# Tokens and x prepared before the last stage, instead of in it

### What does this kernel compute?

```python
xn = _layernorm(x, axis=-1)                       # x: (4, 2048, 256)
# attention: q, k, v from xn, 16 heads of 16
probs = softmax(einsum('bqhd,bkhd->bhqk', q * SCALE, k))
att = einsum('bhqk,bkhd->bqhd', probs, v).reshape(b, s, d) @ Wo.T + bo
# experts: mask from the routing, then
h = gelu(xg @ w1 + b1);  out = h @ w2 + b2        # added up over the experts of a token
z = xn + outs
ffn = (z - mu) / sqrt(var + LN_EPS) * gamma + beta
return x + att + ffn
```

### What does the change do?

`norm` stores the normalised tokens to DRAM, and no longer keeps the statistics. In `attend`, GpSimd handles a half block of tokens in every two heads: in one it rounds the half of `tok_all` into a buffer and leaves the remainder in `tok_all`; SyncE stores the rounded half, then loads a half block of x into the same buffer; in the next head GpSimd adds beta and bo to it, and SyncE stores that. The attention result has one buffer for two. `finish` loads the rounded tokens, the remainders, the normalised tokens and the shifted x, and the VectorE and ScalarE work for them is gone; the raw weights have buffers of their own.

```diff
 # norm, SyncE
+            def store(blk, u):
+                sp.wait_ge(xn_done, blk + 3)
+                sp.dma_start(t["xn_dram"][ds(blk, 1)].rearrange("n p s -> (n p) s"),
+                             xn[u][:, :, :].rearrange("p t d -> p (t d)")).then_inc(xn_stored[u], 16)
...
 # attend, GpSimd
+            def split_half(k):
+                tok = t["tok_all"][:, :, :].rearrange("p n (c s) -> p (n c) s", c=KC)[:, ds(k, 1)].rearrange("p n s -> p (n s)")
+                wait_apart(pool, prepared_out, k * 32 + 16, t["passed"][2])
+                pool.tensor_copy(staged[:, :], tok).then_inc(halved, 1)
+                wait_apart(pool, halved, k + 1, t["passed"][2])
+                pool.tensor_tensor(tok.bitcast(F32R), tok, staged[:, :].bitcast(F32), ALU.subtract).then_inc(prepared, 1)
+
+            def move_half(k):
+                by_tile = staged[:, :].bitcast(F32).rearrange("p (t d) -> p t d", d=D)
+                pool.wait_ge(x_in, (k + 1) * 16)
+                pool.tensor_tensor(by_tile, by_tile, shift_bc[:, :].unsqueeze(1).broadcast_to([P, BLK // D, D]),
+                                   ALU.add).then_inc(prepared, 1)
...
                     copy_v(g + 2, (r + 2) % R)
+                if half is not None:
+                    (split_half if r % 2 == 1 else move_half)(half)
                 if bit is not None:
                     try_bit(bit, last)
...
 # attend, SyncE
+            def put_split(k):
+                sp.wait_ge(prepared, k * 2 + 1)
+                sp.dma_start(t["tok_hi_dram"][ds(k, 1)].rearrange("n p s -> (n p) s"), staged[:, :].bitcast(F32)).then_inc(prepared_out, 16)
+                sp.wait_ge(prepared_out, k * 32 + 32)
+                sp.dma_start(staged[:, :].bitcast(F32).rearrange("p (t d) -> p t d", d=D),
+                             t["x"].rearrange("(n t p) d -> n p t d", p=P, t=BLK // D)[ds(k, 1)].rearrange("n p t d -> (n p) t d")).then_inc(x_in, 16)
+
+            def put_moved(k):
+                sp.wait_ge(prepared, k * 2 + 2)
+                sp.dma_start(t["moved_dram"][ds(k, 1)].rearrange("n p s -> (n p) s"), staged[:, :].bitcast(F32)).then_inc(prepared_out, 16)
...
             put_shift(0, 0)
+            for k in range(2):
+                put_split(k)
+                put_moved(k)
...
                     feed(g + 3, (r + 3) % 2, LOWER, fed_low)
+                if half is not None:
+                    (put_split if r % 2 == 1 else put_moved)(half)
...
 # finish, SyncE
-                sp.dma_start(x_in[:, :, :], t["x_blocks"][ds(blk, 1)].rearrange("n p t d -> (n p) t d")).then_inc(loaded, 16)
+                sp.dma_start(z[:, :, :].rearrange("p t d -> p (t d)"), t["xn_dram"][ds(blk, 1)].rearrange("n p s -> (n p) s")).then_inc(loaded, 16)
+                sp.dma_start(x_in[:, :, :].rearrange("p (n t) d -> p n (t d)", n=KC),
+                             t["moved_dram"][ds(blk * KC, KC)].rearrange("n p s -> p n s")).then_inc(loaded, 16)
+
+            def halves(blk, u):
+                sp.dma_start(xn_hi[u][:, :].bitcast(F32).rearrange("p (n s) -> p n s", n=KC),
+                             t["tok_hi_dram"][ds(blk * KC, KC)].rearrange("n p s -> p n s")).then_inc(xn_in[u], 16)
+                sp.dma_start(xn_lo[u][:, :].bitcast(F32), t["tok_all"][:, ds(blk, 1), :].rearrange("p n s -> p (n s)")).then_inc(xn_in[u], 16)
...
+            for u in range(2):
+                halves(u, u)
             w1_rows = t["w1"].rearrange("(c p) n -> p c n", p=P)
...
                 if not first:
+                    if following:
+                        sp.wait_ge(hidden, blk * EP)
+                        halves(blk + 1, 1 - u)
                     sp.wait_ge(num_split, blk)
...
 # finish, VectorE: renormalise, shift_x and split_xn are gone, on ScalarE round_xn
-                        shift_x(blk - 1)
-                    if following and e == AHEAD + 2:
-                        split_xn(blk + 1, 1 - u)
-                    if e == EP - 1:
-                        renormalise(blk)
```

More of the change, by code:

```diff
@@ L58 @@
 PART = 256
+HALVES = NBLK * KC
 class Chain:
@@ L109, in build @@
         mask_b = nc.dram_tensor("mask_b", [B * E, S], BF16).ap()
+        xn_dram = nc.dram_tensor("xn_dram", [NBLK, P, TPB * D], F32).ap()
+        moved_dram = nc.dram_tensor("moved_dram", [HALVES, P, BLK], F32).ap()
+        tok_hi_dram = nc.dram_tensor("tok_hi_dram", [HALVES, P, BLK], F32).ap()
         inverse_dram = nc.dram_tensor("inverse_dram", [HEADS * BPS, PARTS, BLK], BF16).ap()
@@ L119, in build @@
         warm = sb("warm", [P, 1])
-        stats_all = sb("stats_all", [P, TILES, 2])
         minus_half = sb("minus_half", [P, TPB])
@@ L165, in norm @@
     vg_ps = ps("vg_ps", [P, TPB, BLK])
-    logits, v_all, tok_all, stats = t["logits"], t["v_all"], t["tok_all"], t["stats_all"]
+    logits, v_all, tok_all = t["logits"], t["v_all"], t["tok_all"]
     v_view = v_all[:, :, :, :, :].rearrange("p b h s d -> p b s h d")
@@ L172, in norm @@
     xn_done = sem("n_xn")
+    xn_stored = [sem(f"n_xn_stored{u}") for u in range(2)]
     transposed = sem("n_transposed")
@@ L191, in _, with load @@
         def _(sp):
-            with sp.Fori(0, NBLK // 2) as i:
-                for u in range(2):
-                    blk = i * 2 + u
-                    sp.wait_ge(xn_done, blk + 1)
-                    sp.dma_start(x_in[u][:, :, :], t["x_blocks"][ds(blk, 1)].rearrange("n p t d -> (n p) t d")).then_inc(x_loaded[u], 16)
+            def load(blk, u):
+                sp.wait_ge(xn_done, blk + 1)
+                sp.dma_start(x_in[u][:, :, :], t["x_blocks"][ds(blk, 1)].rearrange("n p t d -> (n p) t d")).then_inc(x_loaded[u], 16)
+            def store(blk, u):
[3 more added lines that the diff above has]
+            for u in range(2):
+                load(u, u)
+            with sp.Fori(1, NBLK // 2) as i:
+                for u in range(2):
+                    load(i * 2 + u, u)
+                    store(i * 2 + u - 2, u)
+            for u in range(2):
+                store(NBLK - 2 + u, u)
+            for u in range(2):
+                sp.wait_ge(xn_stored[u], 16 * (NBLK // 2))
         @block.vector
@@ L217, in scale @@
                 dve.wait_ge(transposed, blk * 2 + 1)
+                if not (isinstance(blk, int) and blk < 2):
+                    dve.wait_ge(xn_stored[u], (blk // 2) * 16)
                 for k in range(TPB):
@@ L267, in _ @@
                     pool.tensor_scalar(var[u][:, :], mv[u][:, :, 1], EPS_LN, None, ALU.add).then_inc(pool_chain, 1)
-                    pool.tensor_copy(stats[:, ds(blk * TPB, TPB), 0], mv[u][:, :, 0])
                     pool.wait_ge(pool_chain, blk + 1)
                     pool.tensor_tensor(rstd[u][:, :], var[u][:, :], t["minus_half"][:, :], ALU.pow).then_inc(rstd_done, 1)
-                    pool.wait_ge(rstd_done, blk + 3)
-                    pool.tensor_copy(stats[:, ds(blk * TPB, TPB), 1], rstd[u][:, :])
         @block.scalar
@@ L486, in attend @@
     v_head = [sb(f"v_head{r}", [P, ST, VW]) for r in range(R)]
-    att = [sb(f"att{r}", [P, BLK]) for r in range(2)]
+    att = sb("att", [P, BLK])
     half_max = [sb(f"half_max{r}", [P, ST, 2]) for r in range(R)]
@@ L510, in attend @@
     att_read = sem("a_att_read")
-    att_out = [sem(f"a_att_out{r}") for r in range(2)]
+    att_out = sem("a_att_out")
+    staged = sb("staged", [P, BLK], F32R)
+    shift_bc = sb("shift_bc", [P, D])
+    x_in, bias_in, bias_added = sem("a_x_in"), sem("a_bias_in"), sem("a_bias_added")
+    halved, prepared, prepared_out = sem("a_halved"), sem("a_prepared"), sem("a_prepared_out")
     held, step_of = sb("held", [B * E, PART]), sb("step_of", [B * E, PART])
@@ L550, in split_shift @@
                 pool.tensor_tensor(shift[:, 1, :], row_max[r][:, :], shift[:, 0, :].bitcast(F32), ALU.subtract).then_inc(shift_done, 1)
+            def split_half(k):
[9 more added lines that the diff above has]
+                                   ALU.add).then_inc(prepared, 1)
             for n in range(R):
                 copy_v(n, n)
+            pool.wait_ge(bias_in, 32)
+            pool.tensor_tensor(shift_bc[:, :], shift_bc[:, :], staged[:, 0:D].bitcast(F32), ALU.add).then_inc(bias_added, 1)
+            pool.wait_ge(bias_added, 1)
+            split_half(0)
             split_shift(0, 0)
+            move_half(0)
+            split_half(1)
+            move_half(1)
             def try_bit(k, last=False):
@@ L570, in try_bit, with step @@
                     do(pool.tensor_tensor(t["cand"][:, :], t["cand"][:, :], t["bits"][:, ds(k + 1, 1)], ALU.add))
-            def step(g, r, following=True, more=True, bit=None, last=False):
+            def step(g, r, following=True, more=True, bit=None, last=False, half=None):
                 if more:
@@ L583, in _ @@
                 for r in range(1, U + 1):
-                    step(i * U + r, r, bit=i * (U // 2) + r // 2 - 1 if r % 2 == 0 else None)
+                    step(i * U + r, r, bit=i * (U // 2) + r // 2 - 1 if r % 2 == 0 else None,
```

(88 more changed lines are left out.)

### What does the profiler show before the change?

One profiled execution on the slowest core, in us unless ns is written; L12 is line 12 of the kernel. 1 busy time (PEld: TensorE's weight loads), 2 busy tenths in 40 slices (PEclk: granted clock), 3 DMA queues, 4 the chain that ended last, 5 costly groups with the idle time before them and its releaser, 6 DMA issues. The chain is left out here.

```text
span 3632.2 us, 69386 instructions
## 1 busy us (share of the span) xinstructions
PE 3403.8 (94%) x19888; PEld 1656.4 (46%) x19888; DVE 2980.4 (82%) x2989; ACT 2475.7 (68%) x4783; POOL 934.3 (26%) x1306
## 2 busy tenths in 40 slices
PE   7869999999999999999999999999999999688887
PEld 6424444444444444444444444444444443577776
DVE  7418888888888888888888888888888882588887
ACT  3544777777777777777777777777777775333332
POOL 2540111111112222111111111111122220366665
PEclk9977999999999999999999999999999996799999
DMA  3671111111111111111111111111111110322222
GB/s 103 187 205 30 47 45 45 43 42 42 43 46 46 48 45 44 42 42 42 46 47 48 45 45 42 42 42 45 47 47 45 45 34 9 103 90 82 86 87 78
DMA packets 101383, 212.81 MB, mean 59 GB/s; under 512 B 11392, under 2 KB 59584, under 8 KB 88832
## 3 DMA queue, kind: packets, MB, share of 16 engines
q1 hardware_dynamic: 98576, 207.68, 18.9%
q10 hardware_dynamic: 2544, 1.62, 0.2%
HBM read 148.42 MB, written 59.77 MB: 57 GB/s over the span
## 5 line engine op out<-in xcount | busy, mean ns | idle before, releaser
L792 DVE TENSOR_REDUCE half_max<-m_ps 128x1 f32<-128x1024 f32 x2048 | 2413.5, 1220 | 430.0 <-PE m_ps L710 420.5
L657 ACT ACTIVATE prob<-s_ps 128x512 f32<-128x512 f32 x4096 | 2131.2, 603 | 612.5 <-PE s_ps L726 608.2
L726 PE MATMUL s_ps<-q_feat,k_feat 50*128 50x512 f32 x4096 | 1506.6, 448 | 8.5 <-ACT prob L657 4.5
L710 PE MATMUL m_ps<-k_feat,q_feat 48*128 48x512 f32 x4096 | 1358.1, 447 | 40.5 <-DMA k_feat<-k_parts 28.8
L726 PEld LDWEIGHTS s_ps<-q_feat,k_feat 50*128 50x128 f32 x4096 | 684.7, 186 | 1236.4 <-ACT prob L657 1108.5
L735 PE MATMUL a_ps<-prob,v_head 128*32 128x512 f32 x8192 | 1105.5, 612 | 33.3 <-issue 33.3
L710 PEld LDWEIGHTS m_ps<-k_feat,q_feat 48*128 48x128 f32 x4096 | 623.1, 187 | 145.6 <-DVE half_max L792 62.8
L550 POOL TENSOR_TENSOR shift<-row_max,shift 128x16 fp32r<-128x16 f32 x64 | 14.1, 221 | 1356.6 <-ACT shift L662 1356.6
L735 PEld LDWEIGHTS a_ps<-prob,v_head 128*32 128x32 f32 x8192 | 163.8, 108 | 284.0 <-issue 218.3
L1076 ACT ACTIVATE g_hi<-g 128x512 fp32r<-128x512 f32 x128 | 80.9, 632 | 307.2 <-DVE g L1117 305.2
L1253 POOL TENSOR_TENSOR g_lo<-g,g_hi 128x512 fp32r<-128x512 f32 x128 | 184.0, 1437 | 189.3 <-ACT g_hi L1076 189.3
(11 more groups left out here) (141 smaller groups left out, 2052.4 us busy)
## 6 DMA issues: line engine op xcount, KB each, us to landing
q_feat<-q_parts SPq DMA_DIRECT2D x128, 256.0 KB
k_feat<-k_parts SPq DMA_DIRECT2D x128, 256.0 KB
q_parts<-parts SPq DMA_DIRECT2D x32, 512.0 KB, 4.9
k_parts<-parts SPq DMA_DIRECT2D x32, 512.0 KB, 4.9
q_feat<-q_parts SPq DMA_DIRECT2D x128, 128.0 KB
k_feat<-k_parts SPq DMA_DIRECT2D x128, 128.0 KB
att_dram<-att SPq DMA_DIRECT2D x64, 256.0 KB, 16.1
mask_bc<-mask_b SPq DMA_DIRECT2D x128, 128.0 KB, 3.4
```

Source lines behind the costliest of these rows:

```text
L657: act.activation(prob[tile(r, kt) % R][:, qb * BLK:(qb + 1) * BLK], s_ps[slot(r, kt, qb, turn) % R][:, :], ACT.Exp).then_inc(exped, 1)
L710: ins = pe.matmul(m_ps[p % 2][:, k * BLK:(k + 1) * BLK], q_feat[r % 2][LOW, qt * P:(qt + 1) * P], k_feat[r % 2][LOW, key:key + BLK], start ...
L726: pe.matmul(s_ps[slot(r, kt, qb, turn) % R][:, :], k_feat[r % 2][UP, kt * P:(kt + 1) * P], q_feat[r % 2][UP, qb * BLK:(qb + 1) * BLK], sta ...
L792: dve.tensor_reduce(half_max[r][:, p // 2, p % 2:p % 2 + 1], m_ps[p % 2][:, :], AX.X, ALU.max).then_inc(maxed, 1)
```

### How long did it take before?

| | |
|---|---|
| median of 3 runs (lowest to highest) | 3611.9 us (3610.35 to 3612.33) |
| the profiled execution, its own time | 3633.97 us |
| its span in the profile | 3632.2 us |
| busy: TensorE, VectorE, ScalarE, GpSimd | 94%, 82%, 68%, 26% |
| attention, 400 to 2980 us: TensorE, VectorE, GpSimd busy | 2526.94, 2280.19, 506.08 us |
| last stage, 3300 to 3400 us: TensorE, VectorE, GpSimd busy | 90.01, 85.39, 60.98 us |
| granted clock in both stretches, DMA share | 1.00; 0.15 and 0.29 |
| shift of x (L1128), VectorE, each of 13 | 1193 ns |
| from issue to landing in the last stage: a mask load of 128 KB, an output store of 512 KB | 3.4 us, 4.0 us |

### Did it help?

About level: a run takes 0.39% less time than it did.

The changed kernel takes 3598.5 us (median of 6 runs, 3591.4 to 3602.2) against 3611.7 us before (3610.4 to 3613.3): a ratio of 0.9961, 95% interval 0.9949 to 0.9974, so 0.4% faster. The forecast was 3635 us.

What follows compares the result with a forecast made beforehand. The prediction took VectorE to hold the pace in the last stage. From 3612 us, 45 less for its blocks, 8 more for starts and stores and 60 more for attention gave 3635 us, range 3572 to 3690 us.

Steps and rivals of the forecast that it cites:

- the attention's price: Attention: GpSimd's addition to x ends near 2046 against 2044.3 us allowed, 2 us too late, in 30 heads 60 us more.
- The forecast's own terms: Attention: store out near 2039 to 2041 or landed near 2051.6, load of x 3.5 to 4 us, addition 1.4 us.
- The rival that the forecast named: Attention: feed drains 2 us sooner, the addition fits the free time, kernel takes 3575 us; chance of faster 0.30.
- the gain of the last stage: Last stage: about 7 us less VectorE work removes 3 of TensorE's 3.3 us wait a block, 45 us over 15 blocks.
- The start of the last stage: Start of the last stage: 5 us more, because four 512 KB loads go ahead of the weights.
- Stores in the first stage and the longer start of attention: First stage and start of attention: the stores and the longer start cost about 3 us together.

### Why the forecast had the wrong sign

**The main cause of the outcome.** The kernel is 0.4% faster (3611.7 to 3598.5 us) because its last stage gained more than its attention lost. The last stage became 26.6 us shorter. Its 15 blocks gave 22.5 us, since VectorE no longer splits, renormalises and shifts there: with that work alone cut down in the kernel before, and no other change, the blocks became 20.5 us shorter and the kernel took 3591.6 us. The end of the stage gave 4.2 us, which are not that work: with it cut down the end took 47.2 us, against 48.1 before and 43.9 after the change. The attention took 17.8 us more over 63 heads in the profiled execution. Of these, 13.6 fall in the 61 heads other than the first and the one at the end of the loop over heads, since GpSimd's addition to x stood ahead of the bit search and made the split of the maxima late: with the addition moved behind the search, all else as changed, the same 61 heads took 0.2 us more than before, TensorE's waits for the split were gone, and the kernel took 3587.1 us.

The sum missed by 36.5 us (3635 against 3598.5), less than its largest term did: the attention was priced 42 us too high and the blocks of the last stage were credited with 22.5 us too much, and the two errors partly cancelled.

**The step that failed most: the attention's price, 60 us forecast, 17.8 measured.** The mechanism was right: the load of x waited for the store of the rounded half, that store for the feed ahead of it in the queue (13.3 us from issue to landing, within the forecast), and the addition and the search pushed the split. The Trainium skill's page "DMA: Bandwidth & Descriptors", section "Queues, rings and completion order", says that each DMA engine consumes the descriptors of one queue in ring order; the trace agrees, with 13.3 us for that store of 256 KB behind a feed against 2.7 us for the load of 256 KB behind nothing. What was mis-sized was the lateness, put at 2 us in each of 30 heads. The forecast's own terms (the store's landing within 2 us, a load of 3.5 to 4 us, an addition of 1.4 us) let the addition end 9.6 to 12.1 us after GpSimd's copy; it took 11.7, near the late end, against the 10.06 us that were free in the one head it had read. The store landed within its window, but the load took 2.7 us and the addition 1.28, so the addition ended 9.6 us after the copy in the median; the free time was 9.6 to 9.7 us in 20 heads and 10.1 in 10. So the split was late in 17 heads, not 30, and mostly by little: TensorE waited 9.8 us in 9 of them. A term that is a small difference of two times near 10 us turned on one or two microseconds. After two of the waits the clock then fell to 0.50: after the longest, of 3.24 us, two heads took 5.3 us more, and after one of 1.6 us two heads took 4.8 us more. The price also varies from one execution to another: in the changed kernel with GpSimd's addition of the last stage cut to one column, whose attention code is the same, the 61 heads took 22.7 us more than before. The rival that the forecast named, a feed that drains 2 us sooner, is not what happened.

**The second step: the gain of the last stage, 45 us forecast for the blocks, 22.5 measured.** It was taken for granted that 7 us less of VectorE's work would remove 3 of the 3.3 us in which TensorE waited in a block. It removed 1.3. Part of VectorE's time was itself waiting for GpSimd. The timeline of before, across the largest stall:

```profile
3320.91 2.86 POOL L1265 TENSOR_TENSOR base<-z,xe_in 128x1024 f32<-128x1024 f32 x1
...
3321.42 3.43 DVE L1160 TENSOR_TENSOR xn_lo<-tok_all,xn_hi 128x1024 fp32r<-128x1024 f32 x1
...
3323.73 2.24 POOL L1253 TENSOR_TENSOR g_lo<-g,g_hi 128x512 fp32r<-128x512 f32 x1
...
3326.12 0.36 PE L1005 MATMUL o_ps<-w_hi,g_hi 128*128 128x256 f32 x1 [1.96 <-POOL g_lo L1253]
```

And VectorE's first split of the next tokens in the same stage, before its blocks begin:

```profile
3091.68 1.23 DVE L1160 TENSOR_TENSOR xn_lo<-tok_all,xn_hi 128x1024 fp32r<-128x1024 f32 x1 [67.06 <-ACT xn_hi L1067]
```

VectorE's split takes 1.23 us alone. Here it began during GpSimd's addition, which ended at 3323.77, and itself ended 1.08 us later, at 3324.85; GpSimd's remainder, issued at 3323.73, ended 1.12 us after that, though it takes 1.3 us. The three ran one behind the other. So the row of 3.43 us held about 1.1 us of delay for the remainder, and the rest was GpSimd's addition, which the change left in place. A run shows it: with the split cut to one column in the kernel before, its row at this place still took 2.35 us, and ended within 0.01 us of GpSimd's addition. The Trainium skill's page "SBUF — State Buffer", section "SBUF: two separate sides", says that the port pair of VectorE and GpSimd is an exclusive lock, held for the whole instruction, also by a VectorE operation with two SBUF inputs against a GpSimd operation that reads SBUF; the trace agrees, with 1.23 us alone against 3.43, and 2.35 for one column. After the change, at the same place:

```profile
3305.67 2.85 POOL L1294 TENSOR_TENSOR base<-z,xe_in 128x1024 f32<-128x1024 f32 x1
...
3308.47 2.98 POOL L1283 TENSOR_TENSOR g_lo<-g,g_hi 128x512 fp32r<-128x512 f32 x2
...
3310.35 0.36 PE L1067 MATMUL o_ps<-w_hi,g_hi 128*128 128x256 f32 x1 [1.44 <-POOL g_lo L1283]
```

GpSimd's addition of 2.85 us stands straight ahead of the remainder, and 1.44 of the 1.96 us of stall remain. With that addition cut to one column the stall went and a block took 27.67 us instead of 29.35.

**The small terms.** The start of the last stage was forecast 5 us longer, since four loads of 512 KB go ahead of the weights; from the last attention store to the first load of `num` it took 42.0 us against 41.9. Stores in the first stage and the longer start of attention were forecast at 3 us, a term that no run shows: up to the first split of the maxima the changed kernel took 298.7 us, and the code of before 300.6 and 297.9 in two profiles; the next head took 52.3 us, and with the code of before 51.0 and 54.1.

**A gain that no term held.** The 4.2 us at the end lie ahead of the last block's variance on GpSimd; from its start to the end both kernels took 11.2 us. Before the change it began 2.60 us after VectorE's last statistics, also with VectorE's work cut down, and after it 0.20 us; over the eight microseconds of TensorE's last products the granted clock was 0.59 and 0.56 before, and 1.00 after.

**What stays open.** Why x landed 9.7 to 11.8 us after the copy in four heads and 7.6 to 9.0 us in the others is not explained; in three of the four the store landed as elsewhere and the load of x itself took 4.8 to 6.8 us. Nor is it shown why GpSimd's variance began sooner at the end, or why the clock fell after a wait of 1.6 us in one head and not after 1.7 us in another. The split of the 17.8 us into waits (9.8), the first head and the end of the loop (4.2) and the rest (3.8) is read from one execution.

### What carries over to other kernels?

Before the work of a shared engine is counted as removable, compare its row with the same instruction at a quiet place of the trace: where VectorE and GpSimd read SBUF side by side, the longer row is partly the other engine's work, and that stays. Extra work on an engine with idle time is free only ahead of a deadline it can't miss: put work that waits for a DMA behind the work that has the deadline, not in front. When a term is the small difference of two long times, read both in every repetition and not in one, and forecast it as a range that includes zero.

### What did the runs show of the hardware?

A stall of TensorE costs more than its length where the granted clock falls after it: 3.24 us of wait, 0.50 of full speed in the next 4 us, and 5.3 us over two heads; 1.6 us of wait, 0.50 for eight microseconds, and 4.8 us over two heads. After waits of 1.4 and 1.7 us elsewhere the clock stayed at 1.00. The last head of attention, where TensorE has only part of its work, ran at 0.52 in one profiled execution and at 1.00 in another, 59.3 against 38.4 us between its last two stores. A VectorE reduction with one input from PSUM took 1219 ns on average with the new GpSimd work in attention and 1220 without it, while the two-input subtraction from SBUF grew from 1.23 to 3.43 us beside GpSimd. It goes the other way too: GpSimd's addition took 2.34 us in the last block, with VectorE idle, and 2.85 us where it began during VectorE's multiplication by the mask.
